# Adding the weighed state blocks in pairs on VectorE before TensorE sums them

### What is the reference?

```python
deltaA = jnp.exp(delta[..., None] * A)                       # A: 384 channels x 16 states
dBu = delta[..., None] * Bm[:, :, None, :] * u[..., None]
def comb(c1, c2):
    a1, b1 = c1
    a2, b2 = c2
    return (a2 * a1, a2 * b1 + b2)
_, h = jax.lax.associative_scan(comb, (deltaA, dBu), axis=1) # along the 128 tokens
y = jnp.einsum('bldn,bln->bld', h, Cm)                       # the sum over the 16 states
return y + u * D
```

### What was edited?

For m = 0, VectorE weighs an even state as before. An odd state it weighs in place in the PSUM bank, waits for that, and adds the weighed block of the even state before it, into the odd state's tile; a new semaphore, `paired`, counts these. TensorE leaves out the sum of each even state with m = 0, and sums the pair instead: 40 sums a slot. All waits that counted weighed blocks with m = 0 or sums are rewritten: `own_weighed` picks the semaphore and value for a block, `sums` counts the sums that are left. GpSimd, before it overwrites an even state's block with m = 0, waits for the pair's addition in place of the sum. ScalarE gets the bank of an odd state's m = 0 back after the addition.

```diff
--- before.py
+++ after.py
@@ -16,7 +16,7 @@
 EXP_SET = "natural_log_exp_and_others"
 
 
-DVE_LINKS = (140, 156)
+DVE_LINKS = (188, 204)
 ACT_LINKS = (29, 30)
 POOL_LINKS = (40, 60)
 
@@ -231,8 +231,8 @@
         full = [sem(f"full{x}") for x in range(SIDE)]
         free = [sem(f"free{x}") for x in range(SIDE)]
 
-        exp_ready, in_ready, scanned, first_weighed, weighed, summed = map(
-            sem, ("exp_ready", "in_ready", "scanned", "first_weighed", "weighed", "summed"))
+        exp_ready, in_ready, scanned, first_weighed, paired, weighed, summed = map(
+            sem, ("exp_ready", "in_ready", "scanned", "first_weighed", "paired", "weighed", "summed"))
         y_free, h_moved, h_copied = map(sem, ("y_free", "h_moved", "h_copied"))
         stat_ready, var_ready, root_ready, rstd_ready, xn_ready = map(
             sem, ("stat_ready", "var_ready", "root_ready", "rstd_ready", "xn_ready"))
@@ -337,6 +337,18 @@
             return (k, beat - lag) if beat >= lag else (k - 1, beat - lag + BEATS)
 
 
+        summing = [x for x in range(BEATS) if not (x % MB < DW and x // MB % 2 == 0)]
+
+        def sums(i, k, x):
+
+            return upto(i, SLOTS * len(summing), k * len(summing) + sum(y <= x for y in summing))
+
+        def own_weighed(i, k, n, m):
+
+            row = k * NS + n
+            return (paired if n % 2 else first_weighed), upto(i, SLOTS * NS // 2 * DW, row // 2 * DW + m + 1)
+
+
         turns = []
         for x in range(BEATS):
             turns += [("scan", x)] + [("soft", m) for m in range(MB) if SOFT[m] == x]
@@ -425,8 +437,10 @@
                 if n == 0:
                     pe.wait_ge(y_free, upto(i, SLOTS * MB, (k - 1) * MB + m + 1))
                     pe.matmul(y_sum[m][:, :], skips[:, l * MB + m, :], u[:, m, :], start=True, stop=False)
+                if x not in summing:
+                    return
                 if m < DW:
-                    pe.wait_ge(first_weighed, upto(i, SLOTS * NS * DW, (k * NS + n) * DW + m + 1))
+                    pe.wait_ge(*own_weighed(i, k, n, m))
                 else:
                     pe.wait_ge(weighed, upto(i, SLOTS * NS * PW, (k * NS + n) * PW + m - DW + 1))
                 pe.matmul(y_sum[m][:, :], ident[:, :], state[n % HRS][:, m, :], start=False, stop=n == NS - 1
@@ -641,7 +655,7 @@
             def load_outputs(k, n):
                 _, s, _ = group_of(k)
                 row = k * NS + n
-                sp.wait_ge(first_weighed, upto(i, SLOTS * NS * DW, (row + 1 - ROWS) * DW))
+                sp.wait_ge(*own_weighed(i, k, n - ROWS, DW - 1))
                 sp.sem_inc(gate_sp, 1)
                 sp.wait_ge(weighed, upto(i, SLOTS * NS * PW, (row + 1 - ROWS) * PW))
                 sp.sem_inc(gate_sp, 1)
@@ -715,7 +729,11 @@
                     pool.wait_ge(w_ready, upto(i, SLOTS * MB, k * MB + m + 1))
                 if m == 0:
                     pool.wait_ge(bw_loaded[row % ROWS], upto(i, 16 * SLOTS * NS // ROWS, 16 * (row // ROWS + 1)))
-                pool.wait_ge(summed, upto(i, SLOTS * BEATS, k * BEATS + x + 1 - HRS * MB))
+                k_, x_ = behind(k, x, HRS * MB)
+                if x_ in summing:
+                    pool.wait_ge(summed, sums(i, k_, x_))
+                else:
+                    pool.wait_ge(*own_weighed(i, k_, x_ // MB + 1, m))
                 pool.tensor_tensor(state[n % HRS][:, m, :], w[s][:, m, :], bw[row % ROWS][:, :], ALU.mult).then_inc(in_ready, 1)
 
             def weigh(k, x):
@@ -853,7 +871,7 @@
                 if kind == "soft":
                     act.wait_ge(delta_set, upto(i, SLOTS * MB, (k + 1) * MB + x + 1))
                 elif m < DW:
-                    act.wait_ge(first_weighed, upto(i, SLOTS * NS * DW, (k * NS + n) * DW + m + 1))
+                    act.wait_ge(*own_weighed(i, k, n, m))
                 else:
                     act.wait_ge(scanned, upto(i, SLOTS * BEATS, k * BEATS + x + 1))
 
@@ -919,7 +937,7 @@
                 if beat in IN_COPY:
                     m = IN_COPY.index(beat)
                     if m == 0:
-                        act.wait_ge(summed, upto(i, SLOTS * BEATS, (k - 1) * BEATS + MB))
+                        act.wait_ge(summed, sums(i, k - 1, MB - 1))
                     tile, _ = take(name + ("in", m))
                     act.activation(u[:, m, :], tile[:, :], ACT.Identity, bias=conv_b[:, l, m:m + 1],
                                    scale=conv_w[:, l, m, 3:4]).then_inc(tap_ready, 1)
@@ -1091,8 +1109,13 @@
                 if m == 0:
                     dve.wait_ge(cw_loaded[row % ROWS], upto(i, 16 * SLOTS * NS // ROWS, 16 * (row // ROWS + 1)))
                 dve.wait_ge(scanned, upto(i, SLOTS * BEATS, k * BEATS + n * MB + m + 1))
-                dve.tensor_tensor(state[n % HRS][:, m, :], tile[:, :], cw[row % ROWS][:, :], ALU.mult
-                                  ).then_inc(first_weighed, 1)
+                if n % 2 == 0:
+                    dve.tensor_tensor(state[n % HRS][:, m, :], tile[:, :], cw[row % ROWS][:, :], ALU.mult
+                                      ).then_inc(first_weighed, 1)
+                else:
+                    link(dve.tensor_tensor(tile[:, :], tile[:, :], cw[row % ROWS][:, :], ALU.mult))
+                    dve.tensor_tensor(state[n % HRS][:, m, :], tile[:, :], state[(n - 1) % HRS][:, m, :], ALU.add
+                                      ).then_inc(paired, 1)
 
             def add_to(to, before_, tile, p):
                 return dve.tensor_tensor(to[:, 2 * p:2 * p + 2, :], before_[:, 2 * p:2 * p + 2, :],
@@ -1104,7 +1127,7 @@
                     d = Y.index(beat)
                     if d == 0:
                         dve.wait_ge(gate_ready, upto(i, SLOTS, k))
-                    dve.wait_ge(summed, upto(i, SLOTS * BEATS, k * BEATS - MB + d + 1))
+                    dve.wait_ge(summed, sums(i, k - 1, BEATS - MB + d))
                     dve.tensor_tensor(gate[s][:, d, :], y_sum[d][:, :], gate[s][:, d, :], ALU.mult).then_inc(y_free, 1)
                 if beat in RES:
                     p = RES.index(beat)
```

### What does the profiler show before the change?

The page is one execution under the profiler, slowest core; times in us unless marked ns, Lnnn a source line. Parts: engine busy times, 40 slices in busy tenths (PEclk is TensorE's granted clock), DMA queues, the critical chain, the costliest instruction groups (busy, mean ns, idle before and its releaser), DMA issues. The chain is left out here.

```text
span 12299.0 us, 153766 instructions
## 1 busy us (share of the span) xinstructions
PE 10450.2 (85%) x33580; PEld 5462.0 (44%) x33612; DVE 9174.5 (75%) x12055; ACT 7041.9 (57%) x12653; POOL 9888.6 (80%) x9217
## 2 busy tenths in 40 slices
PE   5788888888888888888888888888888888888887
PEld 2344444444444444444444444444444444444446
DVE  6777877777777777777778777777777777777771
ACT  4555565655656555555555655556565555555553
POOL 7987887878888888887888878788887888878870
PEclk8899999999999999999999999999999999999996
DMA  3222222222222222222222222222222222222220
GB/s 81 78 73 67 74 72 68 73 68 75 72 69 73 67 73 71 70 74 65 75 69 73 72 68 72 68 75 71 70 72 69 73 72 69 74 66 74 69 67 3
DMA packets 493070, 855.83 MB, mean 70 GB/s; under 512 B 71002, under 2 KB 92224, under 8 KB 492000
## 3 DMA queue, kind: packets, MB, share of 16 engines
q1 hardware_dynamic: 485472, 830.98, 22.1%
q0 software_dynamic: 6528, 13.38, 0.6%
HBM read 825.20 MB, written 18.94 MB: 69 GB/s over the span
## 5 line engine op out<-in xcount | busy, mean ns | idle before, releaser
L719 POOL TENSOR_TENSOR state<-w,bw 128x512 f32<-128x512 f32 x4611 | 5804.2, 1272 | 116.8 <-PE y_sum L432 81.9
L432 PE MATMUL y_sum<-state,ident 128*128 128x512 f32 x9216 | 5047.7, 655 | 299.8 <-POOL state L727 250.6
L727 POOL TENSOR_TENSOR state<-state,cw 128x512 f32<-128x512 f32 x3072 | 3908.9, 1272 | 1432.7 <-DVE state L1084 1429.5
L866 ACT ACTIVATE dA<-delta,decay 128x512 f32<-128x512 f32 x4610 | 3171.0, 690 | 2951.4 <-DVE state L1084 1743.4
L1084 DVE TENSOR_TENSOR_SCAN state<-dA,state 128x512 f32<-128x512 f32 x3072 | 3656.1, 1211 | 548.1 <-ACT dA L866 529.7
L432 PEld LDWEIGHTS y_sum<-state,ident 128*128 128x128 f32 x9216 | 1705.9, 206 | 1844.4 <-issue 1235.1
L1084 DVE TENSOR_TENSOR_SCAN dA<-dA,state 128x512 f32<-128x512 f32 x1536 | 1866.1, 1215 | 244.4 <-ACT dA L866 216.7
L406 PE MATMUL side<-xT,in_w 96*128 96x512 f32 x2328 | 1227.7, 653 | 220.8 <-DVE u L1149 131.0
L1094 DVE TENSOR_TENSOR state<-dA,cw 128x512 f32<-128x512 f32 x1536 | 1062.5, 692 | 160.7 <-DVE dA L1084 0.5
L1176 DVE TENSOR_REDUCE least<-side 128x4 f32<-128x512 f32 x480 | 330.0, 688 | 915.5 <-PE side L560 860.9
L1149 DVE SCALAR_TENSOR_TENSOR u<-side,conv_w,u 128x508 f32<-128x508 f32 (+2 forms) x873 | 647.5, 742 | 415.3 <-ACT u L924 394.4
(11 more groups left out here) (160 smaller groups left out, 11354.9 us busy)
## 6 DMA issues: line engine op xcount, KB each, us to landing
bw<-bc_dram SPq DMA_DIRECT2D x1539, 256.0 KB, 3.2
cw<-bc_dram SPq DMA_DIRECT2D x1537, 256.0 KB, 3.1
out_dram<-ht SPq DMA_DIRECT2D x32, 384.0 KB, 2.8
bc_dram<-x_dbl SPq DMA_DIRECT2D x97, 64.0 KB, 1.6
fetched<-in_emb_dram,rows_now POOLq DMA_INDIRECT x136, 3.5
in_w<-in_in_w_dram SPq DMA_DIRECT2D x1, 1152.0 KB
in_w<-in_in_w_dram SPq DMA_DIRECT2D x1, 576.0 KB
out_w<-in_out_w_dram SPq DMA_DIRECT2D x1, 576.0 KB
```

What stands on the lines that cost most here:

```text
L432: pe.matmul(y_sum[m][:, :], ident[:, :], state[n % HRS][:, m, :], start=False, stop=n == NS - 1).then_inc(summed, 1)
L719: pool.tensor_tensor(state[n % HRS][:, m, :], w[s][:, m, :], bw[row % ROWS][:, :], ALU.mult).then_inc(in_ready, 1)
L727: pool.tensor_tensor(state[n % HRS][:, m, :], state[n % HRS][:, m, :], cw[row % ROWS][:, :], ALU.mult).then_inc(weighed, 1)
L866: act.activation(decays_bank(k, ("scan", x))[:, :], delta[s][:, m, :], ACT.Exp, scale=decay[:, l, m, n:n + 1]).then_inc(exp_ready, 1)
```

### What were the times without the change?

| | before |
|---|---|
| time, median of 3 runs | 12291.17 us (12290.74 to 12330.18) |
| the profiled execution, time and span | 12300.72 us, span 12299.0 us |
| TensorE busy | 10450.2 us (85%) |
| GpSimd busy | 9888.6 us (80%) |
| VectorE busy | 9174.5 us (75%) |
| ScalarE busy | 7041.9 us (57%) |
| the sums (L432), two passes of TensorE each | 9216 passes, 5047.7 us |
| scans (L1084) | 3072 of 1211 ns and 1536 of 1215 ns |
| weighing on VectorE (L1094) | 1536 of 692 ns |
| decays on ScalarE (L866) | 4610 of 690 ns |
| inputs and weighing on GpSimd (L719, L727) | 4611 and 3072 of 1272 ns |
| granted TensorE clock, mean | 0.91 |

### What did the forecast say?

No engine was taken to bound the kernel throughout; it changes by stretch. 234 us saved where TensorE is full, less 161 us cost where VectorE is full, the rest cancelling, made net 73 us less: 12220 us, range 12080 to 12400.

### Faster or slower?

Run time went up by 3.9%.

| | before | after |
|---|---|---|
| time, median | 12300.3 us (4 runs, 12290.74 to 12330.18) | 12783.9 us (4 runs, 12776.3 to 12797.76) |
| the profiled execution, span | 12299.0 us | 12774.6 us |
| TensorE busy, and idle (span less busy) | 10450.2, 1849 us | 10412.8, 2362 us |
| VectorE busy, and idle | 9174.5, 3125 us | 9699.9, 3075 us |
| GpSimd busy, and idle | 9888.6, 2410 us | 9882.8, 2892 us |

The kernel became slower by 3.9%: ratio 1.039, 95% interval 1.0369 to 1.0411, 484 us by the medians.

The account below looks back on a forecast made before the run.

Parts of the forecast that it names:

- VectorE's added time counts only where VectorE is full: In 17 of 64 stretches, VectorE busy 11.0 us or more of 12, the additions' 607 us count: 161 us cost.
- TensorE's saving counts where TensorE is full: In 22 of 64 stretches, TensorE busy 11.6 us or more of 12, the removed sums' 680 us count: 234 us saved.
- in all other stretches a sum saved (0.88 us) and an addition made (0.79 us) cancel: Where TensorE and VectorE both stand in chains of waits, 0.88 us saved against 0.79 us added about cancels.
- the addition takes 0.69 us behind a wait of 0.10 us: On VectorE, 8 additions a slot, each behind one more dependent wait: 6.3 us a slot, 607 us in all.
- the later release of the PSUM bank to ScalarE is mostly hidden: ScalarE gets the decay's bank one addition later, every sixth turn; most of that was expected to hide; no size given.
- GpSimd's new wait for the pair ends in time: GpSimd's inputs come nine turns after the block they overwrite, so its wait should end in time; no size given.
- The way to the other side, at 12390 us: VectorE holds up others in chained stretches too: additions cost 304 us against 234 us saved; with the later bank, 12390 us.

### Why was the prediction wrong?

It forecast 12220 us (12080 to 12400); the kernel took 12783.9 us. **The main cause of the slowdown is the time that 768 additions take on VectorE.** With the additions made and all 48 sums kept, the kernel took 12707 us against 12300, which is 407 of the 484 us. And time on VectorE costs by itself: 768 reductions put into the kernel before, for which nobody waits and which release nothing later, cost 250 us. VectorE is busy 75% of the span, and yet this was no room: with the whole change its idle time is 3075 us against 3125. From 2000 to 11000 us it waits 555 us for TensorE's scores and 353 us for ScalarE's decays, where it was 589 and 390, while GpSimd waits in its turn for VectorE's scans (1429.5 us in all before, 1827.3 after).

- **That VectorE's added time counts only where VectorE is full, in 17 of 64 stretches of 12 us (161 us).** This is the step that failed. The 768 reductions raised VectorE's busy time by 397 us and the time by 250 us: 0.63 of each us, not 0.27. A stretch of 12 us in which VectorE is busy 8 us can still have the scan that GpSimd and ScalarE wait for queued behind the new work; that this is how the cost arises is read from the longer waits and was not measured stretch by stretch.
- **That TensorE's saving counts where TensorE is full, in 22 of 64 stretches (234 us).** Failed too, in the sign. With the 8 sums a slot taken away and nothing added the kernel took 12367 us, 67 us more than before. The 680 us did not leave TensorE: its busy time fell by 319 us, the granted clock went from 0.910 to 0.876 and a pass of the sums from 655 to 688 ns. The prediction took the duration of a pass from a stretch at full clock and kept it, and kept the share of such stretches: between 6000 and 6768 us of the changed kernel 11 of 64 are as full as the 22 were.
- **That in all other stretches a sum saved (0.88 us) and an addition made (0.79 us) cancel.** Not borne out: over the whole kernel the sums were worth nothing and the additions cost most of their time, 0.80 of each us of busy time.
- **That the addition takes 0.69 us behind a wait of 0.10 us.** The addition took 692 ns, the waits 26 us in all or 0.03 us each. The size was right; the sum of 607 us was 557 us.
- **That the later release of the PSUM bank to ScalarE is mostly hidden.** It held: with the reductions ahead of the release the kernel took 12577 us, with them behind it 12565 us.
- **That GpSimd's new wait for the pair ends in time.** It held: in the changed kernel GpSimd idles 100.1 us in front of its inputs, 116.8 us before, and the trace puts 64.3 of it to TensorE's sums and none to the additions.
- **The way to the other side, at 12390 us: VectorE is what the others wait for in the chained stretches too.** That was the mechanism, mis-sized: it charged half of the additions' 607 us (304 us), and 407 us were measured, and it still credited 234 us for the sums, where they gave nothing.

On the clock, what the trace of the changed kernel shows is that after a stretch of 2 us in which TensorE was busy for 0.30 us the clock stood at 0.50, that is 1.2 GHz, and four passes of the input products took 3.78 us instead of 1.88. The Trainium skill, "TensorE: Matmul & The Clock Gate", section "Part 1: The HAM clock gate", says that the array's clock is gated by how busy TensorE has been lately, and names the two states of 1.2 and 2.4 GHz. By that rule less work on TensorE can leave its busy time as it is, and the trace agrees: 37 us less for 1536 passes less. But the clock is not the main cause. With a product of no use in place of each sum that was left out, the clock was 0.883 instead of 0.853 and the time 12798 us. And with the additions alone the clock was 0.890 and the time 12707 us, with the sums alone removed 0.876 and 12367 us: the kernel with the lower clock was faster by 340 us.

Three things stay open. The additions cost 407 us, where the price from the reductions (0.65 us for each us of VectorE's busy time, and 510 us of it) makes 332, an estimate; of the 75 us left, the later bank explains 12. Why the kernel with the sums removed is 67 us slower, and not the same, is not shown: the slower passes go with it, but no run changes the clock alone. And restoring the real sums to the changed kernel gave 77 us back, while products of no use in the same places gave none; the real sums also put GpSimd's wait on the sum in place of the pair, and which of these makes the difference was not tried.

### What carries over to other kernels?

In a kernel whose engines run in program order and meet every few us, the busy share of an engine says little about what more work on it will cost. Ask who waits for it: VectorE, for which two others wait (GpSimd 1430 us and ScalarE 1743 us for its scans, in the kernel before), charged 0.63 to 0.80 of each us that was added, at 75% busy. TensorE, at 85% but with a clock that falls when it idles, gave nothing back for 680 us of work that was taken away. A cheap probe is to put instructions of no use on the engine and to read the price per us before moving real work there; here it gave 0.63 to 0.66, and the real additions cost 0.80.

### What did the runs show of the hardware?

- An addition of 128x512 float32 on VectorE took 692 ns with one operand in PSUM (690 to 693 ns). With all operands in SBUF it took 1506 ns in the mean and anything from 691 to 9791 ns, in a kernel where GpSimd was busy 77% of the span; GpSimd's own operations of 1270 ns rose to 1303 ns in the mean. The Trainium skill, "SBUF — State Buffer", section "SBUF: two separate sides", says that an operation of VectorE with two SBUF inputs and an operation of GpSimd that reads SBUF take a shared pair of ports as an exclusive lock, and that the later one is blocked until the other is through. The trace agrees where one operation of GpSimd is under way (start us, us, engine line):

```profile
6405.68 1.26 POOL L741 TENSOR_TENSOR state<-w,bw 128x512 f32<-128x512 f32 x1
...
6406.07 1.42 DVE L1120 TENSOR_TENSOR state<-state 128x512 f32<-128x512 f32 x1
...
6406.91 1.71 POOL L749 TENSOR_TENSOR state<-state,cw 128x512 f32<-128x512 f32 x1
```

The addition ended 0.55 us after the first operation of GpSimd, and the next one, begun while the addition ran, took 1.71 us instead of 1.27. But an addition that waits is not always let in behind that one operation:

```profile
L1120 DVE TENSOR_TENSOR state<-state x768: 691/1182/9791, 105.5 to 12860.3; 128x512 f32<-128x512 f32 x192
```

```profile
5540.19 9.79 DVE L1120 TENSOR_TENSOR state<-state 128x512 f32<-128x512 f32 x1
```

```profile
5540.85 2.48 POOL L741 TENSOR_TENSOR state<-w,bw 128x512 f32<-128x512 f32 x2
...
5546.95 2.47 POOL L741 TENSOR_TENSOR state<-w,bw 128x512 f32<-128x512 f32 x2
```

This addition, the longest (the row with 691/1182/9791 gives the shortest, the median and the longest in ns), lasted through seven operations of GpSimd that followed each other without a gap (the first two and the last two are shown), and ended 0.56 us after the last. Of the 768 additions 77 took over 2 us.
- TensorE did 925 us of products of no use (1536 passes of 687 ns) at no measurable cost in time, 12798 against 12784 us. Its busy time rose by 348 us only (10761.2 against 10412.8), as at the higher clock its other passes became shorter (the sums from 703 to 667 ns).
- 768 reductions of 676 ns on VectorE, 519 us by themselves, raised its busy time by 397 us: instructions that don't depend on their neighbours overlap with them in the records.
